# A two-layer decoder with cross attention: neighbour chain, experts' product and context conversion in other places

**Trace summary.** One profiled execution on the slowest core, in us unless ns is written; L12 is line 12 of the kernel. 1 busy time (PEld: TensorE's weight loads), 2 busy tenths in 40 slices (PEclk: granted clock), 3 DMA queues, 4 the chain that ended last, 5 costly groups with the idle time before them and its releaser, 6 DMA issues.

```text
span 1868.7 us, 46700 instructions
## 1 busy us (share of the span) xinstructions
PE 1697.8 (91%) x19768; PEld 1341.1 (72%) x19768; DVE 1158.1 (62%) x3067; ACT 912.7 (49%) x1891; POOL 1003.0 (54%) x1088
## 2 busy tenths in 40 slices
PE   5787789899999999999999999999999998999996
PEld 2544477677786777777876877877777777868885
DVE  6355447755676657755676656756677556765653
ACT  2622354456454554456444565445544554545553
POOL 2502363368535684367735584366734686356664
PEclk6675799999999999999999999999999999999998
DMA  6100010000000010000100010000100000000000
GB/s 181 48 1 1 1 30 2 1 2 20 15 2 2 2 31 4 2 2 5 31 1 2 2 31 4 2 2 2 31 4 2 2 2 5 1 2 2 2 5 4
DMA packets 24101, 22.88 MB, mean 12 GB/s; under 512 B 16267, under 2 KB 22133, under 8 KB 23413
## 3 DMA queue, kind: packets, MB, share of 16 engines
q1 hardware_dynamic: 23892, 19.89, 3.9%
HBM read 18.83 MB, written 1.05 MB: 11 GB/s over the span
## 4 chain that ended last, share of the span: by engine, by line
PE 72%; DVE 15%; ACT 8%; POOL 3%; issue 2%; ACTq 0%; POOLq 0%; DVEq 0%
PE ps L941 6%; PE ps L943 6%; PE ps L908 6%; PE ps L942 6%; PE ps L959 5%; PE ps L960 5%; PE ps L961 5%; PE ps L1118 3%; DVE xmax_x L1818 3%; PE ps L981 2%; DVE smax L1740 2%; POOL pr_l L1456 2%; PE ps L782 2%; PE ps L775 1%; PE ps L745 1%
## 5 line engine op out<-in xcount | busy, mean ns | idle before, releaser
L1456 POOL TENSOR_TENSOR xp_l<-xp 128x512 f16<-128x512 f32 (+1 forms) x672 | 657.2, 982 | 612.7 <-ACT xp L1301 612.2
L1301 ACT ACTIVATE xp<-ps 128x512 f32<-128x512 f32 (+1 forms) x672 | 380.3, 566 | 494.5 <-PE ps L943 382.1
L1818 DVE TENSOR_REDUCE xmax_x<-ps 128x1 f32<-128x512 f32 x576 | 387.3, 685 | 179.5 <-PE ps L908 176.1
L1456 POOL TENSOR_TENSOR pr_l<-pr 128x512 f16<-128x512 f32 (+1 forms) x248 | 249.8, 1035 | 114.8 <-ACT pr L1253 114.0
L959 PE MATMUL ps<-c_tok,xp 128*128 128x97 f16 (+1 forms) x1248 | 193.2, 209 | 0.0
L961 PE MATMUL ps<-c_tok,xp_l 128*128 128x97 f16 (+1 forms) x1248 | 192.5, 208 | 0.0
L960 PE MATMUL ps<-c_tok,xp 128*128 128x97 f16 (+1 forms) x1248 | 192.4, 208 | 0.0
L959 PE MATMUL ps<-cx_tok,xp 128*128 128x97 f16 (+1 forms) x1248 | 191.7, 208 | 0.6 <-POOL xp_l L1456 0.6
L961 PE MATMUL ps<-cx_tok,xp_l 128*128 128x97 f16 (+1 forms) x1248 | 191.0, 207 | 0.0
L960 PE MATMUL ps<-cx_tok,xp 128*128 128x97 f16 (+1 forms) x1248 | 190.9, 207 | 0.0
L943 PE MATMUL ps<-xq_h,c_hl 96*128 96x256 f16 (+1 forms) x624 | 172.8, 277 | 0.0
(11 more groups left out here) (361 smaller groups left out, 4360.9 us busy)
## 6 DMA issues: line engine op xcount, KB each, us to landing
ct<-in_ctxT SPq DMA_DIRECT2D x8, 600.4 KB
raw_tok<-in_ctx SPq DMA_DIRECT2D x8, 576.0 KB
c_wg<-in_wg SPq DMA_DIRECT2D x1, 1088.0 KB, 7.4
c_wu<-in_wu SPq DMA_DIRECT2D x1, 1088.0 KB, 9.7
c_wd<-in_wd SPq DMA_DIRECT2D x1, 1088.0 KB, 4.9
xin<-in_x SPq DMA_DIRECT2D x8, 128.0 KB, 2.1
out<-ys SPq DMA_DIRECT2D x8, 128.0 KB, 1.9
c_wd<-in_sel SPq DMA_DIRECT2D x1, 768.0 KB
```

The source lines that it names most:

```text
L1301: fn(xp_slot(i, n)[0:k_, 0:w], bank(first_bank + n % 2, k_, 0, w), ACT.Exp, scale=scale).then_inc(xa_e[i].sem, 1)
L1456: sub = lambda out, a, b_: nc.gpsimd.tensor_tensor(out, a, b_, ALU.subtract)
L1818: red(cross.xmax[:, t, c:c + 1], bank(PART_BANK[q], P, 0, PARTS[c][1]), AX.X, ALU.max).then_inc(xa_xd[1].sem, 1)
```

**Timings so far.**

| what | value |
| --- | --- |
| time, median of 3 runs | 1867.55 us (1866.2 to 1868.79) |
| the profiled execution: its time, its span | 1870.49 us, 1868.7 us |
| TensorE busy | 1697.8 us (91%), 19768 matmuls |
| VectorE busy | 1158.1 us (62%) |
| GpSimd busy | 1003.0 us (54%) |
| ScalarE busy | 912.7 us (49%) |
| chain that ended last, by engine | PE 72%, DVE 15%, ACT 8%, POOL 3% |
| busy TensorE, 0 to 60 us, clock | 37.94 us, 0.66 |
| busy TensorE, 160 to 210 us, clock | 34.68 us, 0.60 |

**Task.**

```python
x = norm(x + self_attention_0(x))    # 16 heads of 8, rotary, causal
x = norm(x + cross_attention_0(x))   # one head of 128: q of x, k and v of ctx, softmax over 1601 keys
x = norm(x + experts_0(x))           # below
x = norm(x + self_attention_1(x))    # 16 heads of 8, causal, relative positions:
#   scores = (Q K^T + Q . rel_k[clip(k - q, -2, 2) + 2]) / sqrt(8); out = attn V + attn . rel_v[...]
x = norm(x + cross_attention_1(x))   # 12 heads of 64, key padding mask, softmax over 1601 keys
x = norm(x + last_ffn_1(x))          # softmax gate over 8 experts, p > 0.3 picks the scale

# experts_0: 32 experts of 64, 8 groups, best 4 groups, best 8 experts, and a shared one
scores = sigmoid(h @ gate_w.T); sc = scores + gate_bias
combine = 2.5 * scores / sum(scores)            # over the 8 chosen experts, 0 elsewhere
g = silu(h w_gate); u = h w_up                  # per expert
routed = sum_e (g * u * combine) w_down         # + (silu(h sh_gate) * (h sh_up)) sh_down
```

**Change tried.** The products of the neighbour chain, their sum and their maximum are issued between the maxima of the score groups, after groups 3, 5, 7 and 9, and one operation then joins both maxima and scales them. The third product of each expert chunk is issued on GpSimd; the next-but-one chunk's gate and up products wait for VectorE's two products instead of the third. The context's conversion on ScalarE is cut in four chunks, issued in the pieces of the norm before the cross attention, and the tokens' conversion in three. In norm 5, GpSimd adds epsilon and negates the mean. The lists of AHEAD are others for every stage; two of them are shown in part.

```diff
@@ -121,7 +121,7 @@
-STEPS = (61, 68, 170, 26, 17)
+STEPS = (44, 51, 134, 25, 16)
...
@@ -400,7 +403,7 @@
-        nw = [count(f"nw{n}", 2) for n in range(7)]
+        nw = [count(f"nw{n}", 3 if n == 5 else 2) for n in range(7)]
...
@@ -435,10 +438,9 @@
-        c_hi = count("c_hi")
-        c_ext = count("c_ext")
+        c_hi = count("c_hi", len(CHUNKS))
         c_lo = count("c_lo")
-        tok_hi = count("tok_hi")
+        tok_hi = count("tok_hi", 3)
...
@@ -478,6 +480,7 @@
+        me_gb = count("me_gb", EC + 1)
...
@@ -542,20 +545,20 @@
...
-            {0: [0, 0, 0, 2, 2, 0, 2, 0, 2, 1, 2, 3, 2, 2, 1, 0, 1, 2, 0, 3, 3, 2, 1, 1, 5, 0, 1, 0, 0, 2, 0, 0, 1],
-             1: [2, 0, 4, 0, 1, 1, 1, 2, 4, 0, 0, 4, 0, 0, 0, 1, 3, 0, 2, 0, 1, 1, 0],
-             5: [0, 3, 0, 2, 1, 3, 2, 0, 0, 1],
-             2: [0, 3, 0, 0, 0, 3, 1, 3, 2, 1, 1, 2, 2, 0, 3, 0, 1, 0, 2, 0, 1, 2, 0, 2, 1, 0, 2, 0, 3, 2, 3, 2, 1, 2, 1],
-             3: [1, 0, 3, 0, 0, 0, 2, 0, 1, 2, 3, 1, 2, 0, 0, 4, 1, 1, 0, 0, 3, 1, 1, 2, 4, 0, 2, 2, 0, 2, 0, 0, 2]},
-            {5: [65, 6, 5, 11, 38, 0, 1, 0, 3, 33]},
...
+            {0: [0, 0, 0, 2, 2, 1, 1, 0, 2, 1, 1, 4, 1, 3, 0, 2, 0, 0, 3, 3, 2, 2, 1, 4, 4, 0, 2, 0, 1, 0, 0, 3, 0],
+             1: [1, 0, 4, 0, 0, 0, 0, 2, 3, 0, 1, 0, 0, 2, 0, 3, 3, 0, 2, 0, 0, 2, 0],
+             5: [0, 1, 0, 3, 3, 2, 0, 2, 0, 0],
+             2: [0, 4, 0, 0, 0, 2, 0, 4, 2, 1, 2, 2, 2, 0, 2, 0, 1, 0, 2, 0, 1, 2, 2, 1, 2, 3, 0, 1, 2, 1, 1, 3, 0, 0, 0],
+             3: [3, 0, 4, 0, 0, 0, 4, 0, 0, 2, 1, 4, 2, 0, 3, 0, 1, 0, 1, 0, 3, 1, 1, 1, 5, 2, 0, 1, 0, 1, 3, 1, 0]},
+            {5: [73, 3, 1, 9, 55, 0, 2, 8, 3, 5]},
...
@@ -840,10 +842,10 @@
-                pe.wait_ge(c_ext.sem, c_ext.at(b, 1))
-                pe.wait_ge(c_hi.sem, c_hi.at(b, 1))
                 pe.wait_ge(xa_ql[0].sem, xa_ql[0].at(b, 1))
                 for q in range(8):
+                    if q < len(CHUNKS):
+                        pe.wait_ge(c_hi.sem, c_hi.at(b, q + 1))
...
@@ -1097,7 +1099,7 @@
                 def up(c):
 
                     if c >= 2:
-                        pe.wait_ge(me_h.sem, me_h.at(b, c - 1))
+                        pe.wait_ge(me_gb.sem, me_gb.at(b, c - 1))
...
@@ -1196,14 +1198,16 @@
             def normalise(b, n, side, res):
 
                 for piece in range(NORM - 1):
-                    if b.known(0) and n == 1 and piece == 0:
+                    if n == 1 and piece < len(CHUNKS):
+                        context_high(b, piece)
+                    if b.known(0) and n == 1 and piece == len(CHUNKS):
                         split_up(0)
                     if b.known(0) and n == 2 and piece == 0:
                         store_up(1)
                     yield
                 if n == 6:
                     act.wait_ge(x_out.sem, b.n * 16 + 16)
-                act.wait_ge(nw[n].sem, nw[n].at(b, 2))
+                act.wait_ge(nw[n].sem, nw[n].at(b, nw[n].per))
                 y = side.nri[:].bitcast(F32)
                 for t in range(QT):
                     m = fn(source[n][:, t, :], res[:, t, :], ACT.Identity, bias=side.nr[:, 1, t:t + 1], scale=y[:, t:t + 1])
@@ -1260,25 +1264,31 @@
-            def context_high(b):
+            def context_high(b, k):
 
                 c = contexts[b.odd]
-                if not b.known(0, 1):
-                    act.wait_ge(xa_s[1].sem, xa_s[1].at(b.plus(-2), TOTAL))
-                elif b.known(1):
-                    act.wait_ge(folded, 2 * XH + 3)
-                act.wait_ge(ct_in.sem, ct_in.at(b, 32))
-                fn(c.h[DC:KE, :], mrow_u8[DC:KE, :], ACT.Identity, bias=xcol[DC:KE, 1:2], scale=xcol[DC:KE, 0:1]).then_inc(c_ext.sem, 1)
-                nc.scalar.copy(c.h[0:DC, :], ct32[0:DC, :]).then_inc(c_hi.sem, 1)
-
-            def tokens_high(b):
+                cols = slice(CHUNKS[k][0], CHUNKS[k][0] + CHUNKS[k][1])
+                if k == 0:
+                    if not b.known(0, 1):
+                        act.wait_ge(xa_s[1].sem, xa_s[1].at(b.plus(-2), TOTAL))
+                    elif b.known(1):
+                        act.wait_ge(folded, 2 * XH + 3)
+                    act.wait_ge(ct_in.sem, ct_in.at(b, 32))
+                fn(c.h[DC:KE, cols], mrow_u8[DC:KE, cols], ACT.Identity, bias=xcol[DC:KE, 1:2], scale=xcol[DC:KE, 0:1])
+                nc.scalar.copy(c.h[0:DC, cols], ct32[0:DC, cols]).then_inc(c_hi.sem, 1)
+
+            def tokens_high(b, k):
 
                 c = contexts[b.odd]
-                act.wait_ge(tok_in.sem, tok_in.at(b, 32))
-                if not b.known(0, 1):
-                    act.wait_ge(xa_pv[1].sem, xa_pv[1].at(b.plus(-2), XH))
-                nc.scalar.copy(c.tok_h[:, 0:NK - 1, :], raw_tok[:, 0:NK - 1, :])
-                nc.scalar.copy(c.tok_h[0:LASTK, NK - 1, :], raw_tok[0:LASTK, NK - 1, :]).then_inc(tok_hi.sem, 1)
+                if k == 0:
+                    act.wait_ge(tok_in.sem, tok_in.at(b, 32))
+                    if not b.known(0, 1):
+                        act.wait_ge(xa_pv[1].sem, xa_pv[1].at(b.plus(-2), XH))
+                tiles_ = slice(4 * k, 4 * (k + 1))
+                m = nc.scalar.copy(c.tok_h[:, tiles_, :], raw_tok[:, tiles_, :])
+                if k == 2:
+                    m = nc.scalar.copy(c.tok_h[0:LASTK, NK - 1, :], raw_tok[0:LASTK, NK - 1, :])
+                m.then_inc(tok_hi.sem, 1)
...
@@ -1321,13 +1331,12 @@
             def context_attention(b):
 
                 stream(b, 1)
-                context_high(b)
                 yield
                 query(b, 0, 0)
                 yield
                 for piece in range(5):
-                    if piece == TOKENS_AT:
-                        tokens_high(b)
+                    if TOKENS_AT <= piece < TOKENS_AT + 3:
+                        tokens_high(b, piece - TOKENS_AT)
...
@@ -1467,13 +1476,16 @@
-                    if done < 2:
+                    if done < nw[n].per:
                         pool.wait_ge(nw[n].sem, nw[n].at(b, done))
 
                 var, y, q = side.nr[:, 0, :], side.nri[:].bitcast(F32), side.nr[:, 1, :]
                 g = nc.gpsimd
                 yield
                 pool.wait_ge(nv[n].sem, nv[n].at(b, 1))
+                if n == 5:
+                    g.tensor_tensor(side.nm[:], side.mv[:, :, 0], minus[:], ALU.mult)
+                    then(g.tensor_tensor(var, side.mv[:, :, 1], small[:], ALU.add))
                 then(g.tensor_tensor(y, var, fixed[:], ALU.pow))
                 then(g.tensor_tensor(q, side.nm[:], y, ALU.mult))
                 for _ in range(NORM - 1):
@@ -1509,16 +1521,14 @@
-                    if piece == 1:
-                        pool.wait_ge(c_hi.sem, c_hi.at(b, 1))
                     if 1 <= piece < 5:
+                        pool.wait_ge(c_hi.sem, c_hi.at(b, piece))
                         k0, n = CHUNKS[piece - 1]
                         m = sub(c.l[:, k0:k0 + n], ct32[0:DC, k0:k0 + n], c.h[0:DC, k0:k0 + n])
                         if piece == 4:
                             m.then_inc(c_lo.sem, 1)
-                    if piece == 5:
-                        pool.wait_ge(tok_hi.sem, tok_hi.at(b, 1))
                     if 5 <= piece < 8:
+                        pool.wait_ge(tok_hi.sem, tok_hi.at(b, piece - 4))
                         tiles_ = slice(4 * (piece - 5), 4 * (piece - 4))
                         sub(c.tok_l[:, tiles_, :], raw_tok[:, tiles_, :], c.tok_h[:, tiles_, :])
...
@@ -1535,6 +1545,20 @@
+            def experts(b):
+
+                for _ in range(2 + 1 + ROUTING - 1):
+                    yield
+                for c in range(EC + 1):
+                    pool.wait_ge(me_gb.sem, me_gb.at(b, c + 1))
+                    nc.gpsimd.tensor_tensor(h2[:, c % 2, :], ga[:, c % 2, :], ub[:, c % 2, :], ALU.mult).then_inc(me_h.sem, 1)
+                    yield
+                    if c == 0:
+                        for _ in range(EC // 4):
+                            yield
+                yield
+                yield from rounds(b, 3, front)
+
...
@@ -1673,10 +1699,13 @@
                 pace()
                 for t in range(QT):
                     m = v.bn_aggr(side.mv[:, t, :], side.st6[:, t, :])
-                step(m)
-                settle()
-                ts(side.nr[:, 0, :], side.mv[:, :, 1], EPS, None, ALU.add)
-                ts(side.nm[:], side.mv[:, :, 0], -1.0, None, ALU.mult).then_inc(nv[n].sem, 1)
+                if n == 5:
+                    m.then_inc(nv[5].sem, 1)
+                else:
+                    step(m)
+                    settle()
+                    ts(side.nr[:, 0, :], side.mv[:, :, 1], EPS, None, ALU.add)
+                    ts(side.nm[:], side.mv[:, :, 0], -1.0, None, ALU.mult).then_inc(nv[n].sem, 1)
                 for _ in range(NORM):
                     yield
 
@@ -1738,6 +1767,21 @@
                     dve.wait_ge(sa_x[i].sem, sa_x[i].at(b, g + 1))
                     t, heads = row_block(g)
```

(40 more changed lines are left out.)

**After the run.** New time over old: 1.0394, so slower.

| what | before | after |
| --- | --- | --- |
| median time | 1867.5 us (4 runs, 1866.2 to 1868.8) | 1943.2 us (4 runs, 1936.7 to 1950.0) |
| ratio, 95% interval | | 1.0394 (1.0366 to 1.0423) |
| span of the profiled execution | 1868.7 us | 1948.1 us |
| TensorE busy | 1697.8 us | 1759.8 us, the same 19768 matmuls |
| granted TensorE clock, mean | 0.947 | 0.911 |

A forecast was written before the change was run, and what follows sets the result against it. TensorE was taken to bound the kernel from 430 to 1230 us. First batch 3 + 1 - 1.5 = 2.5 us, later batches 7.3 us, together 9.8 us won: 1858 us, range 1844 to 1870 us, chance of faster 0.69.

The forecast's parts named there:

- some 12 us in 200: 430 to 1230 us: TensorE busy 187 to 189 of every 200 us, so at most this can be won, where it waits.
- the clock of 0.99: TensorE's clock from 430 to 1230 us, as a share of full speed, read from the profile before the change.
- 3 us won in the first batch: First batch: gain from cutting ScalarE's context conversion, 1.72 + 1.53 us ahead of the query, into four pieces inside the norm.
- 1 us in the first batch: Neighbour chain moved between the maxima: about 1 us of dependent steps off the way to the query's correction, an estimate.
- a quarter of the 29.1 us of waits for maxima and x0q_l: Later batches: 7.3 us to go from TensorE's waits, 24.4 us for cross attention maxima and 4.7 us for x0q_l.
- 1.5 us lost in the first batch: First batch's experts: 17 products on GpSimd, half of them on the chain, with nothing else to fill TensorE.
- 0.2 us: Experts: one product on GpSimd lengthens the way to the down projection by this, from 609 ns for its smallest listed difference.
- The strongest way to the other side: 136 GpSimd products delay xp_l and pr_l; TensorE waits before value products, 0.7 us a batch lost, 1873 us; slower: chance 0.17.
- the rivals: Only one way to a slower kernel was put: in-order GpSimd delaying xp_l and pr_l, 1873 us; slower had chance 0.17.

**Why the prediction was wrong.**

The forecast was 1858 us (1844 to 1870 us), faster; measured were 1943.2 us, 3.9% slower. The main cause is TensorE's clock. In batches 2 to 7 (from the end of layer 1's self attention of batch 1 to the same place of batch 7) idle time went from 77.0 to 81.2 us only, but TensorE ran at half clock for 129.7 us where it had been 27.3 us, and the same matmuls took 46.6 us longer. The change moved TensorE's waits, and the clock fell behind them. Three parts of the change had a share:

- The context's conversion inside the norm. With the old places and the rest of the code changed the kernel took 1940.6 us with it and 1880.7 us without; with the new places 1943.2 us with it and 1916.7 us without.
- The new places. With the rest of the code changed they cost 36.0 us while the conversion stayed before the query (1880.7 to 1916.7 us) and 2.6 us, less than the runs' spread, once it was inside the norm (1940.6 to 1943.2 us). On the kernel before, alone, they took 1927.6 us against 1869.7 us, but about half of the half clock there, 61.4 of 119.5 us, stood behind a wait for the old neighbour chain.
- The experts' product on GpSimd. With it back on VectorE and the rest changed the kernel took 1919.8 us. Under the old places it was not taken back alone; with the conversion before the query, product, chain, tokens' conversion and norm 5 together left the kernel 10.5 us slower than the kernel before (1880.7 against 1870.2 us).

The steps of the prediction:

- It said that TensorE bounds the kernel, so that some 12 us in 200 can be won, and only where TensorE waits. Right about the idle time, and this is the step that failed: it took the clock of 0.99 as given, priced waits by their own length alone, and put the new places at nothing in its sum. That it is the clock was shown by adding work: 17 unread matmuls a batch ahead of the waits for the norm's output and for the routing weights, in the changed kernel, brought it from 1943.2 to 1908.5 us, and half clock in batches 2 to 7 from 129.7 to 27.3 us. A wait's own length cannot be regained by added work.
- That clock has two levels in these traces, full and half: a matmul of 256 f16 columns took 0.27 us at the one and 0.42 us at the other. The Trainium skill, "TensorE: Matmul & The Clock Gate", Part 1, says that the array's clock has two levels, 1.2 and 2.4 GHz, and that TensorE's recent activity picks between them. The traces agree in the number of levels, and the run with added matmuls, 27.3 us of half clock in place of 129.7 us, fits what it says of the activity.
- It said that the conversion in four pieces inside the norm frees the query, 3 us won in the first batch. Wrong in sign, since it left out what the pieces hold up. With the old places, moving the conversion made the first batch's cross attention of layer 0 2.3 us shorter (33.4 to 31.1 us), but the norm's output before it came 6.1 us later (at 61.83 in place of 55.75 us): 3.8 us lost. The pieces take 4.99 us in place of 3.25 us, and ScalarE works in order. In batch 5 of the changed kernel the norm's numbers were there at 1147.62 us, the output xsf was written from 1150.27 us, and TensorE stood 2.60 us. The first chunk also waits for the last scores of two batches back; with the old places ScalarE stood 3.05 us there, its next query was late, and TensorE waited 4.1 us a batch for it.
- It gave the neighbour chain 1 us in the first batch, from no row. With old places and the conversion before the query, the first batch's self attention of layer 1 took 48.5 us in place of 52.2 us, and the wait of 2.5 us for the query's correction was gone; the chain was not changed alone, and the clock was 0.61 in place of 0.57 there, so its own share is open.
- It said that a quarter of the 29.1 us of waits for maxima and x0q_l goes. The direction was right and more went: from 24.4 to 5.7 us for the maxima. But 15.6 us of waits for xsf and 5.9 us for comb came, and idle time in batches 2 to 7 was 81.2 us in place of 77.0 us. With places and conversion undone, the rest of the change did win idle time, 5.9 us in these batches, and still took 1880.7 us, a ratio of 1.0058: TensorE was busy 10.3 us longer there, and the first two batches took 5.0 us more.
- It took about 609 ns for the product on GpSimd, 1.5 us lost in the first batch. Mis-sized: the product took 725 ns against 453 ns on VectorE, 272 ns more, not 0.2 us. With the product back on VectorE and the rest changed, the first batch's experts took 49.1 us in place of 51.4 us, so the term was about 2.3 us there. Over batches 2 to 7 that kernel was 23.3 us shorter than the changed one, and 20.8 us of this are TensorE's busy time, with 95.6 us of half clock in place of 129.7 us.
- The Trainium skill, "GPSIMD Engine Reference", section 3.1, gives an elementwise addition of 2048 f32 elements as 1.96 times as slow on GpSimd as on VectorE. These traces show 1.60 times for the product of 256 elements (725 against 453 ns).
- The strongest way to the other side was put as GpSimd holding up the low halves. It hardly happened: TensorE's wait for xp_l is 0.6 us in the whole span both before and after, and the one for pr_l grew from 2.7 to 4.1 us. The loss came by a road that was not among the rivals.

What stays open: which entries of the lists, and which of chain, product and norm 5, bring each single fall. Neither the chain nor norm 5 was run alone. The 28.0 us of the first two batches are about 15 us of busy and 13 us of idle time (319.2 to 334.2 us busy in stretches of 397.1 and 425.1 us); half clock rose there from 157.0 to 198.0 us. With the new places alone the stretch took 417.4 us, with the changed code under the old places 414.9 us, and with the conversion before the query too 402.1 us.

**What to carry to other kernels.**

In a kernel like this one, which keeps TensorE 94% busy, ask of a change not only how long TensorE waits but where the waits fall: print half-clock time beside idle time, stage by stage, before believing either. In this kernel half clock began within 1.2 us of the long waits that it followed. Lists of places are part of the price of a change: in this kernel the new ones cost 57.9 us on the old code and 2.6 or 36.0 us on the new. Work put "inside a norm" on an engine that works in order stands in front of that norm's last step; it must be shorter than the chain of the other engines, here 3.4 us (1144.27 to 1147.62 us), and must not bring a wait of its own. A cheap test of the clock as a cause is to add matmuls that nobody reads ahead of the waits and see whether the time falls.

**What the runs showed of the hardware.**

- Half clock came behind waits of a few microseconds. In the kernel after, each of the six batches had one TensorE wait of 2.60 us, and half clock began 0.4 to 1.2 us after its end; in batch 5 the wait ended at 1151.2 us and half clock ran from 1151.6 to 1158.4 us.
- Shorter waits were followed by it too. With the new places alone, 10.2 us of half clock began within 0.5 us of the end of a wait of 1.1 us, in each of six batches. In batch 5 of that run the layer 0 cross attention had 6.8 us of half clock behind two waits of 0.9 us.
- Added matmuls that nobody reads lowered the half clock of six batches from 129.7 to 27.3 us and the time from 1943.2 to 1908.5 us.
- ScalarE's conversion of a 3-row mask of bytes to f16 takes 717 ns for 400 columns and 1720 ns for 1601: four pieces take 2.87 us, 1.15 us more than one.
